# Four buffers instead of two for the gated tiles of z and of the down projection

## What was changed

The late tiles get two more buffers. Each of the two weight slots is widened from 1008 to 1024 columns; z weights fill only columns 0 to 511 of a slot, and the upper 512 columns become `th` buffers 2 and 3. Blocks 0 and 2 of z and all down tiles use the old buffers, blocks 1 and 3 of z the new ones. Each buffer has a semaphore of its own for its stores. A load of gate and up weights for the next half, which fills 1008 columns, now waits on the sync queue for the last store out of the upper columns of its slot. `ms` becomes a part of `st`.

```diff
-TH_HALF = DH + JD // 2
+TH_TURNS = [DH // 2 + JD // 2, DH // 2 + JD // 2, DH // 2, DH // 2]
...
-        w_ts = sb("w_ts", [P, 2, 2 * HK * IM])
+        w_ts = sb("w_ts", [P, 2, 2 * CH])
...
-        ms = sb("ms", [P, TB, 3])
+        ms = st[:, :, 0:3]
+        th_tiles = [th[:, 0, :], th[:, 1, :], w_ts[:, 0, CH:2 * CH], w_ts[:, 1, CH:2 * CH]]
...
-        def th_stored(b, h, n):
-            return 16 * ((b * HALVES + h) * TH_HALF + n + 2)
+        def th_slot(h, kind, i, c):
+            if kind == "d":
+                return i % 2
+            if i % 2 == 0:
+                return c
+            off = w_half(h, IT + i)
+            return 2 + (off + c) % 2
+        def th_turn(kind, i):
+            return i // 2 if kind == "z" else DH // 2 + i // 2
+        def th_stored(b, h, t, n):
+            return 16 * ((b * HALVES + h) * TH_TURNS[t] + n + 2)
...
-                    sp.dma_start(w_ts[:, t, :], w_gu[n]).then_inc(s_w[t], 16)
+                    sp.dma_start(w_ts[:, t, 0:WT], w_gu[n]).then_inc(s_w[t], 16)
...
-                        t = c if kind == "z" else i % 2
+                        t = th_slot(h, kind, i, c)
...
-                        sp.dma_start(place, th[:, t, :]).then_inc(s_ths[t], 16)
+                        sp.dma_start(place, th_tiles[t]).then_inc(s_ths[t], 16)
...
                             if h + 1 < HALVES:
+                                t = 2 + w_half(h + 1, what[1]) % 2
+                                sp.wait_ge(s_ths[t], th_stored(b, h, t, DH // 2 - 1))
                                 load_g(what[1], w_half(h + 1, what[1]), w_half(h + 1, what[1]) % 2)
...
-                            act.wait_ge(s_ths[t], th_stored(b, h, (i if kind == "z" else DH + i // 2) - 1))
-                        act.activation(th[:, t, :], psM[:, t, :], ACT.Tanh, scale=0.5).then_inc(s_th, 1)
+                            act.wait_ge(s_ths[t], th_stored(b, h, t, th_turn(kind, i) - 1))
+                        act.activation(th_tiles[t], psM[:, bank, :], ACT.Tanh, scale=0.5).then_inc(s_th, 1)
...
-                        stt(th[:, t, :], th[:, t, :], 1.0, psM[:, t, :], ALU.add, ALU.mult).then_inc(s_mf, 1)
+                        stt(th_tiles[t], th_tiles[t], 1.0, psM[:, bank, :], ALU.add, ALU.mult).then_inc(s_mf, 1)
```

More of the change, by code:

```diff
@@ L263, in build @@
         s_th = sem("s_th")
-        s_ths = [sem("s_ths0"), sem("s_ths1")]
+        s_ths = [sem(f"s_ths{t}") for t in range(4)]
         s_yb = sem("s_yb")
@@ L281, in build @@
             "gpsimd": [(s_u, 8)],
-            "sync": [(s_ths[0], 16), (s_ths[1], 16), (s_out, 16)],
+            "sync": [(s, 16) for s in s_ths] + [(s_out, 16)],
         }
@@ L479, in _ @@
                             sp.wait_ge(s_tfd, t_group(b, h, NS - 1, 0))
-                            for t in range(2):
-                                sp.wait_ge(s_ths[t], th_stored(b, h, DH - 1))
+                            for t in range(4):
+                                sp.wait_ge(s_ths[t], th_stored(b, h, t, DH // 2 - 1))
                             for i in range(DH):
@@ L501, in _ @@
                 for t in range(2):
-                    sp.wait_ge(s_ths[t], th_stored(b, HALVES - 1, TH_HALF - 1))
+                    sp.wait_ge(s_ths[t], th_stored(b, HALVES - 1, t, TH_TURNS[t] - 1))
                 sp.dma_start(gt, g_rows[b].rearrange("(a p) h -> p a h", p=P)).then_inc(s_gl, 16)
@@ L686, in tanh_late @@
                     def tanh_late(kind, i, c):
-                        t = c if kind == "z" else i % 2
+                        t, bank = th_slot(h, kind, i, c), c if kind == "z" else i % 2
                         if kind == "d":
@@ L698, in tanh_late @@
                         else:
-                            act.wait_ge(s_ths[t], th_stored(b, h, (i if kind == "z" else DH + i // 2) - 1))
-                        act.activation(th[:, t, :], psM[:, t, :], ACT.Tanh, scale=0.5).then_inc(s_th, 1)
+                            act.wait_ge(s_ths[t], th_stored(b, h, t, th_turn(kind, i) - 1))
+                        act.activation(th_tiles[t], psM[:, bank, :], ACT.Tanh, scale=0.5).then_inc(s_th, 1)
                     for t in range(2):
-                        act.wait_ge(s_ths[t], th_stored(b, h, -1))
+                        act.wait_ge(s_ths[t], th_stored(b, h, t, -1))
                     if h == 0:
```

## The program it belongs to

```python
xn = layernorm(x)                                  # x: (2, 1024, 512)
# branch s
x_, z = split(xn @ in_proj_w)                      # 1024 channels each
xc = silu(causal_conv(x_, 4 taps))
dt, B, C = rmsnorm of the parts of x_proj(xc);  dt = softplus(dt_proj(dt) + dt_bias)
h_t = exp(dt_t * A) * h_{t-1} + dt_t * B_t * x_t   # 16 states for each channel
y = sum over states of C_t * h_t
s = ((y + D * xc) * silu(z)) @ out_proj_w
# branch g; each linear is a dequantised weight plus a low-rank term
g = silu(down(silu(gate(xn)) * up(xn)))            # inner width 1376
out = x + s * g
```

## Where the time went without the edit

| what | value |
|---|---|
| median of 3 runs | 1293.31 us |
| the profiled execution | 1291.38 us, span 1289.6 us, mean granted TensorE clock 0.962 |
| busy: TensorE / VectorE / GpSimd / ScalarE | 1149.4 (89%) / 1011.1 (78%) / 729.9 (57%) / 696.3 us (54%) |
| chain that ended last, by engine | PE 33%, POOL 26%, DVE 18%, DMA 9%, issue 8%, ACT 3% |
| chain that ended last, DMA z_scratch<-th | 3.3% |
| bytes moved by DMA | 214.27 MB, mean 166 GB/s |

### One profiled run, no edit

One profiled execution on the slowest core, in us unless ns is written; L12 is line 12 of the kernel. 1 busy time (PEld: TensorE's weight loads), 2 busy tenths in 40 slices (PEclk: granted clock), 3 DMA queues, 4 the chain that ended last, 5 costly groups with the idle time before them and its releaser, 6 DMA issues.

```text
span 1289.6 us, 12939 instructions
## 1 busy us (share of the span) xinstructions
PE 1149.4 (89%) x4430; PEld 603.8 (47%) x4430; DVE 1011.1 (78%) x832; ACT 696.3 (54%) x864; POOL 729.9 (57%) x406
## 2 busy tenths in 40 slices
PE   4997759999987999998999884999998699989898
PEld 2443335555543555555444332555554355545543
DVE  2886799998869999995404469999995999989531
ACT  2212757777664777772013374777766477777200
POOL 2000079998805999891220006999990489989311
PEclk9997979999998999998999997999998899999999
DMA  6453218998942699987711121799995159999841
GB/s 224 168 174 140 87 49 205 224 223 226 213 123 81 158 224 216 245 197 214 249 41 33 49 71 34 199 234 212 238 220 143 49 155 232 219 230 204 239 163 41
DMA packets 61027, 214.27 MB, mean 166 GB/s; under 512 B 6490, under 2 KB 6618, under 8 KB 60580
## 3 DMA queue, kind: packets, MB, share of 16 engines
q0 software_dynamic: 16128, 88.09, 34.4%
q1 hardware_dynamic: 43252, 119.70, 27.8%
q10 hardware_dynamic: 1584, 5.68, 1.2%
HBM read 102.52 MB, written 22.85 MB: 97 GB/s over the span
## 4 chain that ended last, share of the span: by engine, by line
PE 33%; POOL 26%; DVE 18%; DMA 9%; issue 8%; ACT 3%; SPq 0%; POOLq 0%; DVEq 0%; ACTq 0%
POOL ub L540 21%; DVE hb L1138 9%; PE psA L768 8%; PE psM L976 8%; PE psM L924 6%; DMA yT<-yc 5%; POOL yT L550 4%; PE psT L902 4%; DMA z_scratch<-th 3%; PE psM L794 2%; DVE dtx L1001 2%; DVE hid L1001 1%; DVE dt L1120 1%; PE psM L914 1%; PE psM L815 1%
## 5 line engine op out<-in xcount | busy, mean ns | idle before, releaser
L540 POOL TENSOR_TENSOR ub<-dtx,bn 128x1024 f32<-128x1024 f32 x256 | 640.2, 2550 | 387.1 <-issue 319.5
L1138 DVE TENSOR_TENSOR_SCAN hb<-psA,ub 128x1024 f32<-128x1024 f32 x256 | 579.9, 2280 | 9.2 <-POOL ub L540 4.4
L660 ACT ACTIVATE psA<-dt,cc 128x1024 f32<-128x1024 f32 x256 | 286.5, 1119 | 152.2 <-DVE hb L1138 115.8
L794 PE MATMUL psM<-xnT,w_ts 128*126 128x512 f32 x704 | 343.5, 618 | 22.5 <-DVE th L1001 19.5
L902 PEld LDWEIGHTS psT<-ident,hb 128*128 128x128 f32 x2048 | 235.5, 142 | 231.5 <-issue 90.8
L902 PE MATMUL psT<-ident,hb 128*128 128x128 f32 x2048 | 285.8, 279 | 63.8 <-DVE hb L1138 33.0
L679 ACT ACTIVATE yc<-psT,ssm 128x512 f32<-128x512 f32 x336 | 217.2, 679 | 51.7 <-PE psT L902 50.3
L794 PEld LDWEIGHTS psM<-xnT,w_ts 128*126 128x126 f32 x704 | 126.2, 197 | 137.6 <-issue 129.5
L924 PE MATMUL psM<-w_dn,hid 126*128 126x512 f32 x352 | 167.6, 605 | 0.0
L1001 DVE SCALAR_TENSOR_TENSOR yT<-psT,ssm,yT 128x512 f32<-128x512 f32 x144 | 105.2, 737 | 53.3 <-PE psT L902 31.4
L550 POOL DMA_DIRECT2D yT<-yc x112 | 108.5, 969 | 20.0 <-ACT yc L679 19.1
(11 more groups left out here) (90 smaller groups left out, 652.9 us busy)
## 6 DMA issues: line engine op xcount, KB each, us to landing
yT<-yc POOLq DMA_DIRECT2D x112, 768.0 KB, 8.5
bn<-ss_rows_scratch SPq DMA_DIRECT2D x64, 512.0 KB, 6.3
w_ts<-w_gu_scratch SPq DMA_DIRECT2D x44, 504.0 KB, 4.4
w_ts<-w_in_dram SPq DMA_DIRECT2D x32, 256.0 KB, 7.2
z_scratch<-th SPq DMA_DIRECT2D x32, 256.0 KB, 8.7
hb<-z_scratch SPq DMA_DIRECT2D x16, 512.0 KB, 9.2
w_gu_scratch<-hid ACTq DMA_DIRECT2D x11, 504.0 KB, 4.3
yT<-x_dram SPq DMA_DIRECT2D x2, 2048.0 KB, 12.0
```

What stands on the lines that cost most here:

```text
L540: pool.tensor_tensor(ub[:, i % 2, :], dtx[:, i, :], bn[:, t, :], ALU.mult).then_inc(s_u, 1)
L660: act.activation(psA[:, i % 2, :], dt[:, i, :], ACT.Exp, scale=negA[:, h * DH + i, bass.ds(n, 1)]).then_inc(s_a, 1)
L794: mm = pe.matmul(psM[0:IM, gu, :], w_ts[:, t, at:at + IM], xnT[:, k, h * CH:(h + 1) * CH], start=(k == 0), stop=(k == HK - 1))
L1138: dve.tensor_tensor_scan(hb[:, t * DH + i, :], psA[:, i % 2, :], ub[:, i % 2, :], 0.0, ALU.mult, ALU.add).then_inc(s_scan, 1)
```

## Timing with the edit

Change in run time: -0.48%.

Over 20 runs the kernel after took 1284.97 us (median), the kernel before 1290.69 us. The ratio is 0.9952 with a 95% interval of 0.9933 to 0.9971: 6.2 us faster, with 3.7 to 8.6 us as the interval. It is taken over the executions in the chip's fast state alone (one of after was slow), and so differs a little from that of the two medians. The profiled execution of after took 1284.03 us, span 1282.2 us, 7.4 us under that of before.

What follows compares the result with a forecast made beforehand. The prediction took ScalarE's 22.1 us of waits for z stores to hold up TensorE in the late slots. An estimated 8.7 to 10.0 us won, less about 1 us given back, led to 1285 us, range 1278 to 1292.

Steps and rivals of the forecast that it cites:

- All waits go: Late slots: with four buffers one comes round after about 19 us, longer than any landing, so all waits go.
- Only 0.39 to 0.45 of the waits count: Late slots: TensorE loses 2.4 to 2.8 us for 6.1 us of waits; for 22.1 us, 8.7 to 10.0 us.
- The route: Late slots: ScalarE, waiting for z stores, can't make the copies that free psT, so TensorE and the scans stop.
- What comes back: Late slots: sooner stores share DMA engines with summing DMAs, rows of B and z weights; about 1 us taken off.
- The queue's new wait costs nothing: Sync queue: the wait before gate and up weights precedes one B load with about a slot in hand; counted nothing.
- The other side: Late slots: DMA engines are the real limit; summing DMAs and a B load come later; about 1299 us, no own chance.

## Looking back

### Why the prediction was right, and where a term was off

The forecast was 1285 us, from 1293.31 us: 8.7 to 10.0 us won, 1 us given back. Measured were 1284.97 us, from a median before of 1290.69 us. The direction was met; the gain was 6.2 us where 8.3 were forecast, which the interval of 3.7 to 8.6 us still holds. That the time itself was met to 0.03 us is luck: between the medians the gain was 5.7 us, so the forecast started 2.6 us too high and took 2.6 us too much off. The gain of 0.48% also falls just short of the 0.5% that the prediction thought more likely passed than not (0.60); the interval, 0.29 to 0.67%, leaves that open.

**The main cause.** ScalarE had waited 22.1 us for z stores to land before it could write the next tanh, and with four buffers it waits for none. With all late tiles put back on two buffers and the rest of the change kept, 19.3 us of these waits and the old time came back (ratio 1.0002 to the kernel before). The wider weight slots and the moved small tile do nothing for the time beyond that ratio's interval, 0.9977 to 1.0026.

**All waits go: right.** The stores still take 9.2 us to land; a buffer now comes round after four tiles in place of two.

**Only 0.39 to 0.45 of the waits count: met, in part by luck.** The four stretches of z tiles (first to last z matmul of a half) shrank by 9.3 us, from 170.7 to 161.4, which is 0.42 of 22.1 us. The share was read from one hole of TensorE, 2.4 to 2.8 us for 6.1 us of waits. Its two rows in the timeline of the kernel before show how the rest is covered:

```profile
292.56 1.14 PE L902 MATMUL psT<-ident,hb 128*128 128x128 f32 x8 [0.45 <-ACT yc L679]
...
300.34 1.23 PE L902 MATMUL psT<-ident,hb 128*128 128x128 f32 x8 [2.32 <-ACT yc L679]
```

While ScalarE waited 2.92 us TensorE had z products left and lost 0.45 us; in the next wait, 3.19 us, it lost 2.32. But VectorE's hole in the same slot was larger: busy 8.88 of 12.28 us, after 11.59 of 11.70 in the slot before, so 3.3 us for the 6.1, a share of 0.54. Over the four stretches VectorE's idle time fell from 11.6 to 1.2 us. And the 9.3 us are already less a new wait of TensorE for z weights: the two stretches with about 1 us of it each took 41.2 and 40.6 us, the two others 39.8. With 39.8 us for all four, 11.5 us would have been won, an estimated share of 0.52. So the share was larger than read, and the new wait took the difference back.

**The route: only half told.** The prediction had it that the copies which free psT stand behind the tanh on ScalarE. They do, and holding ScalarE's copies and decays (four buffers, with the old wait for the store put behind the tanh) brought the old time back: ratio 1.0020 to the kernel before, and z stretches of 168.7 us. But holding VectorE's silu of the tile, with ScalarE free, cost time too: ratio 1.0005, and z stretches of 165.2 us. There are two routes, through the order of ScalarE and through that of VectorE. How much of the 9.3 us goes by each is not shown: held alone, they gave back 7.3 and 3.8 us in the z stretches, and the time lost beyond that is not placed. Moving the copies ahead of the tanh with two buffers won nothing (1.0033), but that order also made every tanh later.

**What comes back: the mis-sized term.** About 1 us was taken off because the stores that come sooner share the DMA engines with other transfers. More came back, in two places. One is TensorE's new wait for z weights, 1.9 us, inside the z stretches and so inside their 9.3 us. The load with the longest of these waits was issued at 288.63 us (288.69 before) and landed in 11.4 us (12.0 before): the weights came no later than before, the z products came to them sooner. But the stores do share with it: with a quarter of each z store (and four buffers) that load landed in 9.0 us, TensorE's own wait is gone, and the z stretches fall from 161.4 to 159.8 us. The wait does not belong to four buffers alone: with all late tiles back on two and the rest of the change kept, TensorE waited 1.4 us for z weights, once.

The other place is the down projection, whose four stretches (first to last matmul) grew from 240.8 to 243.0 us, by 2.2 us: 1.3 us in the first half and 0.9 in the last. Windows of these two halves, before and then after; the third number from the end is the granted clock:

```profile
311.30:372.60 61.30, 59.13 (x252) 32.80 (x251) 45.94 (x36) 41.67 (x51) 37.39 (x21) 1.00 0.82 203
...
1165.80:1225.80 60.00, 56.45 (x236) 32.31 (x235) 44.35 (x34) 29.19 (x38) 37.40 (x21) 0.97 0.88 220
```

```profile
309.20:371.80 62.60, 60.72 (x252) 33.85 (x251) 45.34 (x35) 41.11 (x50) 37.27 (x21) 0.97 0.82 199
...
1157.50:1218.50 61.00, 57.59 (x236) 33.37 (x235) 44.31 (x34) 29.22 (x38) 37.47 (x21) 0.94 0.89 223
```

In both halves the granted clock fell by 0.03 and TensorE was busy 1.1 to 1.6 us longer. In the first one the longest down matmul took 1062 ns where it took 595 before. TensorE had been idle for the weights of dt just ahead of it, 1.88 us after and 2.17 us before, so much the same idle time came once with and once without a fall of the clock. In the Trainium skill, "TensorE: Matmul & The Clock Gate", section "What's actually happening", an idle engine's clock goes from 2.4 to 1.2 GHz; matmuls of 592 and of up to 1062 ns in one stretch agree with two levels. The three other kernels with two buffers (the rest of the change kept, the copies ahead of the tanh, a quarter of each store) took 242.2 to 242.5 us in these stretches, so most of the growth over the low 240.8 us needs no new buffers. I take it for a matter of the single run and not of the change; that fits these traces, but isn't shown.

**The queue's new wait costs nothing: right.** In the first half the loads of gate and up weights for the next one, which now wait for a store, are issued at 321.28 us (315.00 before), but the load of B behind them at 323.06 us (325.28 before), and GpSimd has no row of waits for a B load.

**The other side didn't come.** It had the DMA engines as the real limit, and 1299 us. They went from 0.96 to 0.99 up to 1.01 to 1.02 busy in the z stretches, and moved more (241 to 244 GB/s in place of 229 to 238). They were not the limit that took the gain back; VectorE with 39.7 and TensorE with 39.0 us of work in two stretches of 39.8 us nearly are. The bytes still cost something: with a quarter of each z store and four buffers the kernel took 1278.38 us, 6.6 us under the kernel after, and only 1.6 us of that lie in the z stretches. The rest is not placed.

### What to carry to other kernels

Where an engine waits for a store to free a buffer, compare the landing time with the time until the buffer comes round; more buffers can remove the whole wait (22.1 us went to none), and making the store smaller may not (64 KB landed in 8.0 us, 256 KB in 8.7). Take the gain not from the waits of the engine that stands at the buffer but from the holes that they leave in every engine that is nearly full, here 7.2 us less of them in TensorE and 10.5 in VectorE for 22.1 us of waits, and then see what those engines meet next. A wait in one in-order engine also holds whatever is ordered behind its consumer, so look for a second route before you reorder: moving the copies ahead of the waiting tanh won nothing.

### What the runs showed of the hardware

- Two slots of the kernel after, one behind the other and both with a DMA share of 1.03, moved 245 and 258 GB/s: a share near 1 did not mean that no more could be moved.
- Executions of one kernel spread with the clock that they were granted, but not with it alone: of the 20 runs of the kernel after, the five at 0.962 or more took 1278.6 to 1285.8 us, one at 0.956 took 1294.0, but one at 0.957 took 1282.7. A single profiled pair can't place a difference of 2 us outside the stretches that the change touches.
- The landing of a store in a stretch where the DMA engines are 0.96 to 1.02 busy depends little on its size: with two buffers 8.0 us for 64 KB and 8.7 for 256 KB, at the least 3.1 and 3.8, and with four buffers 7.9 and 9.2. It depends much on the stretch. These are the stores of 256 KB in the trace of the kernel before (times, KB each, median us to landing): of z, of the down tiles out of the same buffers, and of the output. Half of the output stores lie in the last 43.6 us, where the DMA engines were 0.13 busy.

```profile
z_scratch<-th SPq DMA_DIRECT2D x32, 256.0 KB, 8.7
...
g_scratch<-th SPq DMA_DIRECT2D x16, 256.0 KB, 4.8
...
out_dram<-hid SPq DMA_DIRECT2D x16, 256.0 KB, 2.0
```

The Trainium skill, "DMA: Bandwidth & Descriptors", section "Anatomy of one DMA", gives a fixed part of about 2.0 us, measured on another issue path; no run here shows that part by itself. The 2.0 us of the output stores hold a fixed part and the moving of 256 KB together. That the rest of the 8.7 us is spent behind the other transfers is the likely reading, but it was not tried.
